# Sorted experts in batches of 48 and 16, and a linear attention that turns rows from the residual

**Profiler page.** The page is one execution under the profiler, slowest core; times in us unless marked ns, Lnnn a source line. Parts: engine busy times, 40 slices in busy tenths (PEclk is TensorE's granted clock), DMA queues, the critical chain, the costliest instruction groups (busy, mean ns, idle before and its releaser), DMA issues. The chain is left out here.

```text
span 2174.1 us, 47639 instructions
## 1 busy us (share of the span) xinstructions
PE 1977.7 (91%) x16091; PEld 1707.1 (79%) x16091; DVE 1495.2 (69%) x4010; ACT 1265.1 (58%) x3814; POOL 1321.0 (61%) x1485
## 2 busy tenths in 40 slices
PE   6899968999999999999999999999999749999881
PEld 3455547999999999999999999999998738887760
DVE  3799965677777777777777777777777535555554
ACT  3455545666666666666666666666666414444552
POOL 4688856566666666666666666666666614445564
PEclk9999978999999999999999999999999979999995
DMA  3411110000000000000000000000000022223334
GB/s 98 116 35 30 35 32 6 8 14 19 16 17 15 21 15 16 15 21 16 15 15 21 16 16 14 21 16 16 14 21 16 16 77 62 73 71 94 107 104 125
DMA packets 112148, 80.00 MB, mean 37 GB/s; under 512 B 11518, under 2 KB 105288, under 8 KB 111784
## 3 DMA queue, kind: packets, MB, share of 16 engines
q1 hardware_dynamic: 92420, 50.52, 8.4%
q0 software_dynamic: 8640, 17.97, 2.5%
q10 hardware_dynamic: 10852, 8.46, 1.4%
HBM read 44.34 MB, written 32.57 MB: 35 GB/s over the span
## 5 line engine op out<-in xcount | busy, mean ns | idle before, releaser
L745 POOL TENSOR_TENSOR x_prob<-x_prob,x_inv 128x496 f32<-128x496 f32 x514 | 521.5, 1015 | 475.9 <-DVE x_inv L916 473.2
L830 ACT ACTIVATE x_prob<-x_ps_S,x_nmax 128x248 f32<-128x248 f32 x1028 | 473.1, 468 | 202.8 <-DVE x_nmax L910 201.2
L910 DVE TENSOR_REDUCE x_nmax<-x_ps_S 128x2 f32<-128x496 f32 x515 | 345.2, 670 | 112.2 <-PE x_ps_S L519 107.6
L856 ACT COPY x_probT<-x_ps_T 124x512 f32<-124x512 f32 x512 | 299.9, 586 | 182.1 <-PE x_ps_T L1199 179.2
L517 PE MATMUL x_ps_S<-x_kT_lo,x_G_hi 128*128 128x248 f32 x1030 | 329.6, 320 | 0.0
L1199 PE MATMUL x_ps_T<-ident,x_prob 128*124 128x128 f32 x2048 | 319.1, 278 | 4.8 <-POOL x_prob L745 3.8
L1199 PEld LDWEIGHTS x_ps_T<-ident,x_prob 128*124 128x124 f32 x2048 | 233.3, 140 | 70.7 <-POOL x_prob L745 26.7
L519 PE MATMUL x_ps_S<-x_kT_hi,x_G_hi 128*128 128x248 f32 x1030 | 286.1, 278 | 0.0
L518 PE MATMUL x_ps_S<-x_kT_hi,x_G_lo 128*128 128x248 f32 x1030 | 284.6, 276 | 0.0
L1491 POOL DMA_INDIRECT sorted_results<-e_y,e_x_rows x142 | 145.3, 1023 | 201.5 <-DVE e_y L1620 191.2
L1144 PE MATMUL x_ps_O<-x_probT,x_V 124*64 124x128 f32 x4096 | 251.9, 276 | 0.4 <-ACT x_probT L856 0.4
(11 more groups left out here) (236 smaller groups left out, 4464.8 us busy)
## 6 DMA issues: line engine op xcount, KB each, us to landing
e_x_rows<-sorted_rows SPq DMA_DIRECT2D x142, 66.0 KB
x_nk<-latents SPq DMA_DIRECT2D x34, 124.0 KB
lin_x_rows<-in_x SPq DMA_DIRECT2D x32, 128.0 KB, 2.3
latents<-lin_nlat SPq DMA_DIRECT2D x32, 128.0 KB, 1.9
turned_rows<-w_rows SPq DMA_DIRECT2D x32, 128.0 KB, 1.7
e_all_xT<-turned_rows SPq DMA_DIRECT2D x32, 128.0 KB
e_back<-sorted_results SPq DMA_DIRECT2D x16, 256.0 KB
out_dram<-e_result SPq DMA_DIRECT2D x16, 256.0 KB
```

What stands on the lines that cost most here:

```text
L745: nc.gpsimd.tensor_tensor(prob[:, k], prob[:, k], inv[:, k].unsqueeze(2).broadcast_to([P, 2, K]), ALU.mult).then_inc(prob_ready, 1)
L830: nc.scalar.activation(prob[:, k, h, :], ps_S[:, n % BANKS, h * K:(h + 1) * K], ACT.Exp, bias=nmax[:, k, h:h + 1], accum_out=total[:, k, h ...
L856: nc.scalar.copy(probT[0:KT, s % (2 * GANG)], ps_T[0:KT, s % 2, :]).then_inc(probT_ready, 1)
L910: nc.vector.tensor_reduce(nmax[:, k, :], ps_S[:, n % BANKS, 0:2 * K].rearrange("p (h k) -> p h k", h=2), AX, ALU.max, negate=True).then_in ...
```

**Starting point.**

| | us |
|---|---|
| median of the runs | 2175.82 |
| the profiled execution, its own time | 2175.79 |
| its span in the profile | 2174.1 |
| PE busy, VectorE busy, ScalarE busy, GpSimd busy | 1977.7, 1495.2, 1265.1, 1321.0 |
| linear attention: one pair starts about every | 8.1 |
| cross attention: moment statistics of the last pair end at | 1728.6 |
| cross attention: PE idle for the low half of the keys (GpSimd), 31 waits in all | 11.5 |
| experts: groups of the shared MLP ahead of the blocks, from | 1759.3 |
| experts: one group of the shared MLP with its eight blocks | 19.0 |
| experts: last result of the blocks sent at | 2127.9 |

**Computes.**

```python
# 1 linear attention, 16 heads of 8: q, k through softplus, running sums over the sequence
kv = cumsum(k[..., :, None] * v[..., None, :], axis=1)
out = einsum('zsD,zsDe->zse', q, kv) / sum(q * cumsum(k), -1)
x = layernorm(x + out @ Wo.T + bo)
# 2 cross attention: queries from layer_norm(x), keys and values from [layer_norm(ctx), layer_norm(x)]
attn = softmax(q @ k.T * scale)                       # 16 heads of 64, 248 keys
x = layernorm(x + (attn @ v) @ Wout)
# 3 mixture of 8 experts, the best 2 for each token, and a shared MLP
scores = softmax(x @ gate_w.T); w, i = top_k(scores, 2); w = w / w.sum() * 2.5
y = sum over the two of w * (silu(x @ w_gate[i]) * (x @ w_up[i])) @ w_down[i]      # hidden 176
x = layernorm(x + y + (silu(x @ sw_gate) * (x @ sw_up)) @ sw_down)                 # hidden 352
```

**Patch.**

- Linear attention: `x` is loaded once, into the residual, in six chunks on SyncE's queue, and TensorE turns the rows from there; the pair's transposes come one pair ahead, before the running sums; the two biases of query and key, high and low part, are added by one matmul for both sequences instead of four.
- The expert batches are 48 and 16 sequences (103 and 39 blocks, 142 together as before).
- Cross attention makes the first batch's table on one partition in round 26, closes its regions, and loads the first 12 blocks' rows and two groups of turned rows near its end. GpSimd makes the keys' halves one unit earlier, with one normalisation moved behind.
- The last round's normalisation, routing and scatter, and the rank step of the one before, go into the expert stage, among its first ten steps. The second table is made in steps 10 to 28.
- Shared MLP: no group ahead of the blocks; 14 groups from step 8, the last two behind the last block.
- Reading back: nine groups from step 114, one every three steps (before: eight from step 82, every seven), five read buffers instead of four and four buffers of sums and results instead of two; seven groups behind the last block.

```diff
-BATCHES = 2
-PER = B // BATCHES
+PER = (48, 16)
+BATCHES = len(PER)
+BLOCKS = [(2 * per * S + EXPERTS * (P - 1)) // P for per in PER]
...
 # linear attention
-            for n in range(4):
-                act.dma_start(X[:, n * QUART * D:(n + 1) * QUART * D].rearrange("s (b d) -> s b d", d=D),
-                              x[n * QUART:(n + 1) * QUART].rearrange("b s d -> s b d")).then_inc(res_loaded[n], 16)
-                if here(t):
-                    wait(sp, xT_psum, t - 1)
-                    sp.dma_start(x_rows[:, par], rows_of(x, t, slice(0, S))).then_inc(x_loaded[par], 16)
+            for n in range(len(CHUNKS)):        # pairs 0, 1, 4, 8, 16, 24
+                load_chunk(n)
...
+            turn_rows(0)
                 if here(t):
-                    wait(pe, aT_ready, s3)
-                    pe.wait_ge(x_loaded[par], landed(t, par))
-                    for u in range(2):
-                        last = nc.tensor.transpose(ps_t[:, u * S:(u + 1) * S], x_rows[:, par, u, :], ident[:])
-                    last.then_inc(xT_psum, 1)
                     pe.wait_ge(xT_ready, t + 1)
                     wait(pe, pos_ready, t)
+                    nc.tensor.matmul(ps_qk[:], ones[:], b_qk_parts[:].rearrange("p u f -> p (u f)"), start=True, stop=False)
                     for u in range(2):
-                        out = ps_qk[:, u * QK:(u + 1) * QK]
-                        nc.tensor.matmul(out, ones[:], b_qk_part[1][:], start=True, stop=False)
-                        nc.tensor.matmul(out, ones[:], b_qk_part[0][:], start=False, stop=False)
-                        last = nc.tensor.matmul(out, turned[:, u, :], w[:, 0:QK], start=False, stop=True)
+                        last = nc.tensor.matmul(ps_qk[:, u * QK:(u + 1) * QK], turned[:, u, :], w[:, 0:QK], start=False,
+                                                stop=(u == 1))
...
                 if here(t) or here(s3):
                     last.then_inc(vy_psum, 1)
+                if here(t + 1):
+                    turn_rows(t + 1)
...
 # cross attention, SyncE
+                if r == MADE + 2:
+                    slots.close_regions(sp, slots.empty, 0)
...
+            for q in range(LOADS):
+                slots.load_rows(sp, q)
+            for g in range(2):
+                slots.load_all(sp, g)
 # GpSimd
-                    if s in (5, 6) and r:
-                        normalise(r - 1, s - 5)
+                    if s in (5, 8) and r:
+                        slots.normalise(pool, r - 1, s // 8)
-                    if s == 7:
+                    if s == 6:
                         keys_hi(r + 1, 1 - par)
-                    if s == 8:
+                    if s == 7:
                         keys_lo(r + 1, 1 - par)
...
-            for k in range(4):
-                scatter(last - 1, k // 2, k % 2)
-            deviation(last)
-            for u in range(2):
-                normalise(last, u)
-            keep(last)
-            twin(last)
-            for k in range(4):
-                scatter(last, k // 2, k % 2)
 # VectorE
+                    if r == MADE:
+                        for k in (s,) if s < 13 else (s * 2 - 13, s * 2 - 12):
+                            slots.table(dve, 0, k)
...
-            route(ROUNDS - 2, 17, STEPS)
-            route(ROUNDS - 1, 0, STEPS)
...
 # experts
-    BACKS = 4
-    EARLY = 2
-    FIRST_BACK = BLOCKS + 11
-    BACK_EVERY = 7
-    BACK = GROUPS // BATCHES
+    BACKS = 5
+    DEEP = 4
+    SHARED_FROM = 8
+    LATE = 2
+    FIRST_BACK = FIRST_BLOCK[1] + 11
+    BACK_EVERY = 3
+    BACK = 9
+    CLOSE_AT = 30
+    TABLE_AT = 10
+    ROUTE_LAST = {0: (LAST - 1, RANK_STEP, SLOT_STEP), 1: (LAST - 1, SLOT_STEP, STEPS), 2: (LAST, 0, 2), 4: (LAST, 2, 9),
+                  5: (LAST, 9, RANK_STEP), 7: (LAST, RANK_STEP, 22), 8: (LAST, 22, STEPS)}
...
-            for g in range(EARLY):
-                for k in range(PIECES):
-                    if g + k:
-                        shared(g, k)
-            pe.wait_ge(table_ready, TABLE)
...
+                if t == 0:
+                    slots.ranks(pe, ps_s, LAST - 1)
+                if t == 1:
+                    slots.turn_rows(pe, ps_s, ident, LAST)
+                if t == 2:
+                    slots.logits(pe, ps_s, LAST)
+                if t == 6:
+                    slots.ranks(pe, ps_s, LAST)
...
+            for g in range(GROUPS - LATE, GROUPS):
+                for k in range(PIECES):
+                    shared(g, k)
```

More of the change, by code:

```diff
@@ L148, in load @@
                      ).then_inc(self.mlps_loaded, 16)
-BATCHES = 2
-PER = B // BATCHES
[L153 to L157, removed]
-WIDTH = D + 4
+PER = (48, 16)
+BATCHES = len(PER)
+FIRST = [sum(PER[:n]) for n in range(BATCHES + 1)]
+REGION = [per * S + P for per in PER]
+BLOCKS = [(2 * per * S + EXPERTS * (P - 1)) // P for per in PER]
+FIRST_BLOCK = [sum(BLOCKS[:n]) for n in range(BATCHES + 1)]
@@ new lines, with batch_of @@
+TOTAL = FIRST_BLOCK[BATCHES]
+SPARE = [blocks - 2 * per * S // P for blocks, per in zip(BLOCKS, PER)]
+BATCH_ROWS = [EXPERTS * region + spare * P for region, spare in zip(REGION, SPARE)]
+FIRST_ROW = [sum(BATCH_ROWS[:n]) for n in range(BATCHES + 1)]
+PER_CLOSE = EXPERTS + max(SPARE)
+WIDTH = D + 4
+GROUP = 4
+TOKENS = GROUP * S
+GROUPS = B // GROUP
+SET = 3
+LOADS = 4
+RING = SET * LOADS
+ROUTE_SCALE = 2.5
+TOP = -16.0
+STEPS = 26
+RANK_STEP, SLOT_STEP = 17, 19
+TABLE = 19
+def batch_of(pair):
+    return max(n for n in range(BATCHES) if pair * 2 >= FIRST[n])
@@ L168, in __init__ @@
         self.turned = nc.dram_tensor("turned_rows", (B // 2, D, 2 * S), F32, kind="Internal").ap()
-        self.base = room.sbuf("base", [P, BATCHES, EXPERTS])
+        raw = later.rows[:].rearrange("p n f -> p (n f)")
+        at = 8 * WIDTH
+        self.staged = raw[:, 0:at].rearrange("p (b c u w) -> p b c u w", b=2, c=2, u=2)
+        self.xT = raw[:, at:at + 4 * S].rearrange("p (b t) -> p b t", b=2)
+        at += 4 * S
+        longest = max(BLOCKS)
+        self.passed = raw[0:1, at:at + longest * EXPERTS]
@@ new lines, in __init__ @@
+        at += longest * EXPERTS
+        self.over = raw[0:1, at:at + max(PER) * EXPERTS]
+        at += max(PER) * EXPERTS
+        self.summed = raw[0:1, at:at + EXPERTS * EXPERTS].rearrange("o (e f) -> o e f", f=EXPERTS)
+        at += EXPERTS * EXPERTS
+        self.upto = raw[0:1, at:at + EXPERTS * EXPERTS].rearrange("o (e f) -> o e f", f=EXPERTS)
+        at += EXPERTS * EXPERTS
+        self.found = raw[0:1, at:at + 2 * longest].rearrange("o (n k) -> o n k", n=2)
+        at += 2 * longest
@@ new lines, in __init__ @@
+        self.count, self.needed, self.until, self.skip = (
+            raw[0:1, at + n * EXPERTS:at + (n + 1) * EXPERTS] for n in range(4))
+        self.x_rows = later.wkv[:, 0:RING * WIDTH].rearrange("p (n w) -> p n w", w=WIDTH)
+        self.empty = later.wkv[:, 0:PER_CLOSE * WIDTH].rearrange("p (n w) -> p n w", w=WIDTH)
+        self.all_xT = later.wq[:].rearrange("p (n t) -> p n t", n=2)
+        self.base = room.sbuf("base", [P, BATCHES, EXPERTS])
+        self.empty_id = room.sbuf("empty_id", [P, PER_CLOSE], U32)
@@ new lines, in __init__ @@
+        self.half = room.sbuf("half", [P, GROUP])
+        self.gwT = room.sbuf("gwT", [P, EXPERTS])
+        self.ids = room.sbuf("ids", [P, 2, B], U32)
+        self.index = room.sbuf("index", [P, EXPERTS])
+        self.before = room.sbuf("before", [P, P], F32R)
+        self.ones = room.sbuf("ones", [P, P], F32R)
+        self.shifted, self.score, self.equal, self.order, self.rest, self.place = (
+            room.sbuf(n, [P, 2, EXPERTS]) for n in ("shifted", "score", "equal", "order", "rest", "place"))
@@ new lines, in empty_rows @@
+    def empty_rows(self, pool, rows, n, k):
+        if k == 0:
+            self.nc.gpsimd.memset(rows, 0.0).then_inc(self.empty_ready, 1)
+        elif k == 1:
+            self.nc.gpsimd.iota(self.empty_id[:], [[P, PER_CLOSE]], base=2 * B * S + n * PER_CLOSE * P, channel_multiplier=1
+                                ).then_inc(self.empty_ready, 1)
+        else:
+            pool.wait_ge(self.empty_ready, n * 3 + 2)
+            self.nc.gpsimd.tensor_copy(rows[:, :, D].bitcast(mybir.dt.uint32), self.empty_id[:]).then_inc(self.empty_ready, 1)
@@ new lines, in turned_rows, with scores_of, turn_rows @@
+    def turned_rows(self, act, bank, n):
+        act.wait_ge(self.xT_psum, n + 1)
+        wait(act, self.turned_stored[n % 2], n // 2 * 16)
+        self.nc.scalar.copy(self.xT[:, n % 2, :], bank[:, 0:2 * S]).then_inc(self.xT_ready, 1)
+    def scores_of(self, act, n):
+        act.wait_ge(self.shifted_ready, n + 1)
+        wait(act, self.routed, n * STEPS)
+        self.nc.scalar.activation(self.score[:], self.shifted[:], ACT.Exp).then_inc(self.score_ready, 1)
+    def turn_rows(self, pe, bank, ident, n):
+        pe.wait_ge(self.staged_ready, n * 2 + 2)
+        for u in range(2):
```

(158 more changed lines are left out.)

646 lines of the change are left out of this document (269 added, 377 removed).

**Effect.** The edit saved 3.3% of the run time.

The changed kernel takes 2103.26 us (median of four runs, 2102.41 to 2103.97) against 2175.64 us before: the ratio is 0.9668, with a 95% interval from 0.9651 to 0.9685. The profiled execution took 2103.97 us and its span is 2102.1 us, 72.0 us less than the 2174.1 us of before.

What follows compares the result with a forecast made beforehand. Three stretches were each bound by something else: TensorE's order of work paced linear attention, TensorE bound cross attention. Savings 26 + 6 + 55 - 7 + 12 = 92 us gave about 2084 us; predicted 2085 us, from 2060 to 2118.

Steps and rivals of the forecast that it cites:

- the passage from cross attention to the experts: Between cross attention and experts: first block near 1732 us instead of the steady walk at 1787.2 us, 55 us saved.
- Linear attention: Linear attention: quicker pace 15 us, stall while later weights load 6 us, earlier start 5 us; together 26 us saved.
- The pace: Linear attention: TensorE's round shortens about 1.2 us, VectorE then binds at about 7.6 us a pair, 15 us saved.
- The stall behind the weight load: Linear attention, while later weights load: the stall hits pair loads that no longer exist; 6 us counted as saved.
- the queue of latents: Linear attention: stores of the latents still queue behind the weights, so only 6 us was counted for the stall.
- The start: Start of linear attention: ScalarE no longer issues the residual loads ahead of its first copy, 5 us saved.
- Cross attention: Cross attention, bound by TensorE: earlier keys give back at most 11.5 us, table making costs about 2; 6 us net.
- What was feared: Cross attention: moved keys and table crowd GpSimd and VectorE, 96 us, giving about 2186 us; slower by over 0.2%: 0.03.
- The walk: Walk over blocks, 339 us before: eight light steps ahead, GpSimd pacing the last ones at about 2.4 us; 7 us lost.
- Behind the last block: After the last block: about 21 us shared work, then two groups, some 12 us; 34 us against 46.5, 12 saved.

**Why the prediction was right in its range and wrong in two terms.**

The time, 2103.3 us, was within the forecast range and the direction held, but the forecast was 2085 us: of 92 us expected, 72 came. Two terms of the sum were mis-sized, by 9 and 14 us; the others came out 3 us better than forecast.

**The main cause is the passage from cross attention to the experts.** Before, 58.7 us lay between the last pair's statistics and the steady walk over blocks; after, the first block follows 1.2 us behind them. The forecast was 55 us. With the serial routing of the last pair put back alone, the first block comes 26.1 us later behind the statistics; with the table, the closing transfers and the first loads put back alone, 15.4 us later; with both put back it comes 43.0 us later and the whole is 30.9 us slower. The other 14.4 of the 57.4 us were not isolated. Before, two groups of the shared MLP, 20 us on TensorE, ran there beside the closing transfers and the loads; their work was not removed but moved behind the last block.

**Linear attention: right in sum, wrong in its parts.** Forecast 26 us, measured 25.0 in the traces and 25.5 with the old function put back alone. The pace went from 8.13 to 7.87 us a pair, not to the forecast 7.6; over the stretch, with its first and last pairs, that gave 6.2 us where 15 were expected. VectorE binds, as forecast, but its work grew: an operation on four elements a partition took 0.15 us and now takes 0.65 us, where it meets GpSimd at work (shown at the end). The stall behind the weight load went away whole, 9.7 us for the forecast 6; the queue of latents that was feared to stall in its place did not. The start came 9.1 us earlier for the forecast 5. Two parts too small and one too large met in a good sum by chance.

**Cross attention.** Forecast 6 us, that is at most 11.5 us of waits gained and 2 us paid for making the table; measured 7.6 us from the end of linear attention to the last statistics. TensorE's waits for the low half of the keys, 11.5 us in 31 times, are gone from the trace. From the last sum of numerators to the last statistics, four kernels that make the table of the 48 sequences there take 1423.9 to 1424.2 us, and the two that have the table and the closing transfers put back behind it take 1421.7 and 1421.3 us. So these cost 2 to 3 us, as forecast. What was feared, that the moved keys and the table make TensorE wait 3 us more in each of the 32 rounds, did not come.

**The walk: the first step that failed.** The forecast was that the walk over the 142 blocks loses 7 us, from 339 (340.1 in the trace) to 346, since eight light steps (without a piece of the shared MLP) stand ahead of it and GpSimd, which takes part in reading results back every three steps instead of every seven, paces the last steps at about 2.4 us. The walk took 356.1 us. The mis-sized part is this pace: the last 22 steps took 65.4 us, about 3.0 us each, where they took 50.2 us before and 2.4 us each would make 53. They host seven groups read back instead of two. With the batches of 32 and 32 and the groups spaced seven steps apart they took 53.7 us, but the 112 steps ahead of them, which then hosted six groups instead of two, took 280.8 us instead of 271.4: each group costs some 2 us wherever it stands. GpSimd's own work did not fill these steps: it was busy 40.6 us of 58. TensorE waited 14.6 us there, before it could turn the next block, for VectorE to be done with the turned rows of the one before (5.9 us before the change), and VectorE, which has the groups read back in its program, waited 7.5 us for them; and TensorE's granted clock was 0.79 of full speed instead of 0.89, so that the same steps kept it busy 43.2 us instead of 37.6. That split is read from the traces, no run shows it by itself. Part of the 65.4 us stays open: in four of the five other kernels that leave the program of these steps as it is, they took only 61.2 to 62.7 us, in the fifth 65.1.

The last pair's routing, taken off the critical path, was laid among the first steps and has a price there too. With it put back at the end of cross attention, the first sixteen steps took 31.9 us instead of 39.3, so it cost some 7 us of the 26 that it had saved at the passage; in a pair of kernels that both have the table and the first loads at the start of the experts, taking the routing out of the walk was worth 4.9 us.

**Behind the last block: the second step that failed.** The forecast was that TensorE does 21 us of shared work, that reading back goes on beside it, that some 12 us for two last groups follow (these make 33), and that the end comes after 34 us instead of 46.5. It came after 48.8 us, so 2 us were lost where 12 were expected. VectorE's program alternates a product of the shared MLP with a group read back; it waits for the group, and TensorE waits 15.5 us for VectorE. With most of the products put ahead of the groups, and ScalarE's gates with them, the stretch takes 35.7 us and the kernel 2091.1 us. The work was sized well, 20.6 us busy; what was left out is that engines run their programs in order, so that the two streams did not overlap.

**The batches.** With 32 and 32 sequences and the spacing of before, the kernel takes 2104.9 us: the uneven batches in the change's name carry none of the gain that this measurement can show.

**What to carry to other kernels.**

Look first for the place where every engine waits for one serial chain between two stages; making its table and loads in the stage before, and finishing its tail in the stage after, was worth more here than any pace. Charge moved work where it lands: the routing that was laid among the blocks cost there some 7 us of the 26 that it had saved, and each group read back among the blocks some 2 us. Where two streams of work share an engine's program, put the one that feeds the busiest engine ahead of the one that waits for a transfer; that order, changed on VectorE and ScalarE, was worth 12 us.

**What the runs showed of the hardware.**

VectorE and GpSimd hold each other up in this trace, on plain float32 operations whose inputs all lie in SBUF. In linear attention before, GpSimd's addition to the residual ran 0.73 us and VectorE's shift (128x4) 0.15 us. After, they meet (timeline of the kernel after):

```profile
126.92 0.68 DVE L719 TENSOR_TENSOR lin_qk<-lin_pos,lin_log 128x512 f32<-128x512 f32 x1
126.94 1.24 POOL L615 TENSOR_TENSOR X<-X,lin_b_o 128x256 f32<-128x256 f32 x1
127.52 0.68 DVE L725 SCALAR_TENSOR_TENSOR lin_shift<-lin_mom,lin_scale 128x4 f32<-128x4 f32 x1
```

and the same two in the kernel before:

```profile
149.19 0.73 POOL L295 TENSOR_TENSOR X<-X,lin_b_o 128x256 f32<-128x256 f32 x1
149.89 0.68 DVE L398 TENSOR_TENSOR lin_qk<-lin_pos,lin_log 128x512 f32<-128x512 f32 x1
150.49 0.15 DVE L404 SCALAR_TENSOR_TENSOR lin_shift<-lin_mom,lin_scale 128x4 f32<-128x4 f32 x1
```

GpSimd's addition starts 0.02 us behind VectorE's, takes 0.51 us longer than when alone, and the shift behind it ends with it, at 128.2 us, after 0.68 us instead of 0.15. From 100 to 240 us the means over 18 pairs are 0.65 us for the shift and 1.21 us for the addition. With the linear attention of before put back, which takes the meeting away along with the rest of that change, they are 0.155 and 0.727 us again. No run took the meeting away by itself, so the 0.5 us a pair that it costs VectorE is read from the trace, not shown by an experiment.

The Trainium skill says in "SBUF — State Buffer", section "SBUF: two separate sides", that the two engines share a port pair as an exclusive lock, held for a whole instruction, and that a VectorE operation with two inputs in SBUF takes it against a GpSimd operation that reads SBUF. The trace agrees in the order of the ends: the addition ends 0.58 us behind VectorE's 128x512 operation, and the shift 0.02 us behind the addition, both by less than the 0.73 and 0.15 us that they take alone.

TensorE's granted clock was 0.79 of full speed in the light steps from 1988 to 2046 us, where TensorE was busy 43.2 us of 58, and 1.00 in the stretches of linear attention quoted above.
